# Block maxima and context statistics in the first self-attention, and a new order of work in the 8-dim attentions

**Profile.** The page is one execution under the profiler, slowest core; times in us unless marked ns, Lnnn a source line. Parts: engine busy times, 40 slices in busy tenths (PEclk is TensorE's granted clock), DMA queues, the critical chain, the costliest instruction groups (busy, mean ns, idle before and its releaser), DMA issues.

```text
span 2633.6 us, 41325 instructions
## 1 busy us (share of the span) xinstructions
PE 1938.9 (74%) x15845; PEld 1531.2 (58%) x16008; DVE 1470.7 (56%) x3370; ACT 857.1 (33%) x1571; POOL 403.2 (15%) x291
## 2 busy tenths in 40 slices
PE   4995777667676799997997445749888888857843
PEld 3884666556555566665776333526666665636632
DVE  5775777666665444444664323663535445456666
ACT  2552333411111223323653112324444434323322
POOL 1111111121111100021111341231111111112200
PEclk9997777777887799998997676979888888869965
DMA  9000000100000000001000132000000000000000
GB/s 215 12 0 1 1 0 0 65 1 0 0 0 0 10 1 0 0 1 38 7 5 23 19 85 62 8 0 1 0 0 0 0 0 0 0 5 7 5 1 16
DMA packets 65593, 38.78 MB, mean 15 GB/s; under 512 B 20119, under 2 KB 61031, under 8 KB 65255
## 3 DMA queue, kind: packets, MB, share of 16 engines
q1 hardware_dynamic: 63975, 35.03, 5.5%
q0 software_dynamic: 1536, 2.62, 0.5%
HBM read 34.23 MB, written 5.51 MB: 15 GB/s over the span
## 4 chain that ended last, share of the span: by engine, by line
PE 53%; DVE 26%; ACT 10%; issue 6%; POOL 2%; SPq 2%; DMA 1%; DVEq 1%; ACTq 0%; POOLq 0%
PE RING L881 5%; PE PS L2198 5%; PE PTP L1451 4%; PE RING L2198 3%; PE OPS L252 3%; PE RING L1435 3%; PE PTP L2198 3%; PE RING L235 2%; PE PS L1439 2%; PE TPS L2198 2%; PE PS L191 2%; SPq L770 2%; PE OPS L2198 2%; PE PS L198 1%; PE PTP L171 1%
## 5 line engine op out<-in xcount | busy, mean ns | idle before, releaser
L391 POOL TENSOR_TENSOR work_arena<-work_arena,rs 128x1024 f32<-128x1024 f32 (+1 forms) x64 | 107.9, 1687 | 766.6 <-DVE rs L368 592.3
L1488 ACT ACTIVATE work_arena<-RING,QS 112x512 f32<-112x512 f32 x128 | 88.0, 687 | 224.4 <-PE PS L1439 224.4
L252 PE MATMUL OPS<-arena_b,work_arena 128*128 128x128 f32 x896 | 141.0, 324 | 23.4 <-ACT work_arena L306 21.6
L252 PEld LDWEIGHTS OPS<-arena_b,work_arena 128*128 128x128 f32 x896 | 130.8, 233 | 44.9 <-ACT work_arena L306 30.3
L1525 DVE SCALAR_TENSOR_TENSOR work_arena<-PS,QS,work_arena 112x512 f32<-112x512 f32 x128 | 95.8, 751 | 98.6 <-ACT work_arena L1488 98.4
L881 PE MATMUL RING<-xT,arena_b 128*128 128x128 f32 x1024 | 140.6, 296 | 4.8 <-ACT xT L283 3.6
L881 PEld LDWEIGHTS RING<-xT,arena_b 128*128 128x128 f32 x1024 | 133.6, 211 | 8.7 <-ACT xT L283 5.4
L1435 PE MATMUL RING<-work_arena,arena_a 128*112 128x512 bf16 x384 | 108.7, 393 | 29.5 <-DVE work_arena L1525 18.4
L2529 POOL TENSOR_TENSOR arena_b<-work_arena,arena_b 128x256 f32<-128x256 f32 x64 | 54.9, 883 | 479.5 <-ACT work_arena L2340 479.5
L1451 PEld LDWEIGHTS PTP<-arena_a,work_arena 112*128 112x128 f32 x1024 | 118.6, 192 | 2.8
L1451 PE MATMUL PTP<-arena_a,work_arena 112*128 112x128 f32 x1024 | 118.9, 275 | 0.0
(11 more groups left out here) (477 smaller groups left out, 4588.0 us busy)
## 6 DMA issues: line engine op xcount, KB each, us to landing
arena_a<-in_L_ffn_w SPq DMA_DIRECT2D x2, 1792.0 KB, 21.3
cx<-in_ctx SPq DMA_DIRECT2D x48, 64.0 KB, 1.7
expert_rows<-in_const_zeros SPq DMA_DIRECT2D x1, 2048.0 KB, 18.0
arena_b<-in_L_ffn_experts_inter SPq DMA_DIRECT2D x1, 2048.0 KB, 10.4
arena_a<-in_L_ffn_experts_out SPq DMA_DIRECT2D x8, 256.0 KB, 4.7
work_arena<-expert_rows SPq DMA_DIRECT2D x8, 256.0 KB, 4.9
arena_a<-in_L_ffn_w SPq DMA_DIRECT2D x8, 224.0 KB, 7.4
arena_b<-in_L_xattn_W_fused SPq DMA_DIRECT2D x1, 1088.0 KB, 5.4
```

The costliest lines, as they stand in the source:

```text
L252: ins = p.matmul(m.OPS[:, 0:128], l, r, start=(k == 0), stop=(k == len(mats) - 1))
L391: g.tensor_tensor(Pv, Pv, bk(rs), ALU.mult).then_inc(ev["probs"].sem, 1)
L1488: s.activation(m.SG[0:kf, c % 2, :], src, ACT.Silu, scale=scales[0][0:kf, 4 * e + c:4 * e + c + 1])\
```

**Timings so far.**

| what | value |
|---|---|
| time, median of 3 runs | 2630.78 us (2626.75 to 2633.23) |
| profiled execution, its own time | 2635.45 us |
| its span | 2633.6 us |
| TensorE busy (PE) | 1938.9 us, 74% |
| VectorE busy (DVE) | 1470.7 us, 56% |
| ScalarE busy (ACT) | 857.1 us, 33% |
| chain that ended last | PE 53%, DVE 26%, ACT 10%, issue 6% |
| layer-0 self-attention | 35.8 to 226.5 us |
| layer-0 cross-attention | 240.8 to 495 us |
| layer-2 attention | 1592 to 1735.7 us |
| layer-3 attention | 2335 to 2530 us |

**Computes.**

```python
# x: (32, 64, 128); ctx_1024: (32, 64, 128)
x = x + tanh(g_xattn[0]) * L0_xattn(layernorm(x), ctx, ...)   # self-attention, then cross-attention
x = x + tanh(g_ffn[0])   * L0_ffn(...)    # weights quantised in blocks of 128: one scale and
                                          # one bound for each block, from its maximum and minimum
...
def _L2_xattn_ref(x, context, Wq, bq, Wk, bk, Wv, bv, Wo, bo):      # 16 heads of 8 dims
    q = x @ Wq.T + bq
    k = context @ Wk.T + bk
    v = context @ Wv.T + bv
    scores = einsum('bhtd,bhcd->bhtc', q, k) / sqrt(8)
    out = einsum('bhtc,bhcd->bhtd', softmax(scores), v)
    return out.reshape(B, T, D) @ Wo.T + bo
...
def _L3_xattn_ref(...):    # 16 heads of 8 dims; K and V by one of 8 weight matrices for each
    ...                    # key row; a mask is added to the scores before the softmax
```

**Change tried.** In layer 0 the maxima and minima of the weight blocks are computed in the self-attention, eight blocks a tile in tiles 2 to 15, together with the context's statistics (`block_bounds`). The scales are then computed for all 112 blocks at once (`block_scales`), and the cross-attention keeps only the scaling and clipping of the blocks (`clip_blocks`). In `narrow_attention` a step begins with the scores of tile n + 1, the three projections are of tile n + 3 and stand together, the input is turned for tile n + 4 and loaded and normalised for tile n + 5; queries, split keys and values have more buffers, and the three projections and the head outputs have ranges of RING of their own. In layer 2 the value bias goes through the output projection once, so that ScalarE spreads the values in both layers.

```diff
@@ -418,27 +418,29 @@
     ev = m.ev
     used = ["xn", "x_turned", "xT", "piece0", "piece1", "piece2", "kept0", "kept1", "kept2", "heads_split",
             "scores", "shifted", "exped", "p_turned", "pT", "pv", "o_scaled", "o_turned", "oT", "out", "done"] + list(a.extra)
-    q_bank, k_bank, v_bank = m.RING[:, 0:512], m.RING[:, 512:1024], m.TPS[:, 256:512]
+    heads = m.RING[:, 0:256].rearrange("q (c y) -> q c y", y=32)
+    q_bank, k_bank, v_bank = m.RING[:, 512:640], m.RING[:, 640:768], m.RING[:, 768:896]
     PSv = m.PS[:, :].rearrange("q (p c k) -> q c p k", p=2, c=8)
     mx = m.mx[:, 0:16].rearrange("q (c p) -> q c p", p=2)
     rs = m.rs[:, 0:16].rearrange("q (c p) -> q c p", p=2)
-    heads = q_bank[:, 0:256].rearrange("q (c y) -> q c y", y=32)
-    o_bank = m.OPS[:, 256:384]
+    o_bank = m.RING[:, 256:384]
+    AHEAD, BEHIND = 5, 1
     def steps(eng, own, step):
-        def static(n):
-            step(n, n % 2, [0 <= n + k < NT for k in range(3)] + [0 <= n - 1 < NT])
+        def one(n, u, inside):
+            step(n, u, {k: inside or 0 <= n + k < NT for k in range(-BEHIND, AHEAD + 1)})
             if own:
                 own.restart()
-        for n in range(-2, 2):
...
+        first, last = 2, NT - AHEAD - 1
+        rounds = (last - first + 1) // 4
+        for n in range(-AHEAD, first):
+            one(n, n % 4, False)
+        with eng.Fori(0, rounds) as i:
+            for k in range(4):
+                one(4 * i + first + k, (first + k) % 4, True)
+        for n in range(first + 4 * rounds, NT + BEHIND):
+            one(n, n % 4, False)
     def prob(v):
         return m.PROB2[:, v * 1024:v * 1024 + 1024].rearrange("q (c p k) -> q c p k", c=8, p=2)
@@ -450,120 +452,137 @@
         at = ((2 * u + b) * 8 + c) * 32
         return m.VP[:, at:at + 18]
-    def spread_v(put, bank, u):
+    def keep_v(s, u):
         for b in range(2):
             for h in range(2):
                 at = (2 * u + b) * 256 + 8 * h
                 dst = m.VP[64 * h:64 * h + 64, at:at + 256].rearrange("p (c x) -> p c x", c=8)[:, :, 0:8]
-                ins = put(dst, bank[64 * b:64 * b + 64, 64 * h:64 * h + 64].rearrange("p (c x) -> p c x", c=8), h, b)
+                ins = s.activation(dst, v_bank[64 * b:64 * b + 64, 64 * h:64 * h + 64].rearrange("p (c x) -> p c x", c=8),
+                                   ACT.Copy)
         return ins
     def pe(p):
+        def values(t, u):
+            p.wait_ge(ev["pT"].sem, ev["pT"].base + t + 1)
+            p.wait_ge(ev["kept2"].sem, ev["kept2"].base + t + 1)
+            if some(t):
+                p.wait_ge(ev["oT"].sem, ev["oT"].base + t)
...
+        def output(t):
+            p.wait_ge(ev["oT"].sem, ev["oT"].base + t + 1)
+            if some(t):
+                p.wait_ge(ev["done"].sem, ev["done"].base + t)
+            p.matmul(m.OPS[:, 0:128], m.ident[:, :], a.bias, start=True, stop=False)
+            p.matmul(m.OPS[:, 0:128], m.OT1[:, :], a.w_out, start=False, stop=True).then_inc(ev["out"].sem, 1)
+        def projections(t, u):
+            p.wait_ge(ev["xT"].sem, ev["xT"].base + t + 1)
+            if some(t):
+                p.wait_ge(ev["kept2"].sem, ev["kept2"].base + t)
+            for w in a.pieces[1].get("needs", []):
+                p.wait_ge(ev[w].sem, ev[w].base + t + 1)
+            a.pieces[0]["pe"](p, q_bank, t, u).then_inc(ev["piece0"].sem, 1)
+            a.pieces[1]["pe"](p, k_bank, t, u).then_inc(ev["piece1"].sem, 1)
+            a.pieces[2]["pe"](p, v_bank, t, u).then_inc(ev["piece2"].sem, 1)
+        def scores(t, w):
+            if some(t):
+                p.wait_ge(ev["shifted"].sem, ev["shifted"].base + t)
+            p.wait_ge(ev["kept0"].sem, ev["kept0"].base + t + 1)
+            p.wait_ge(ev["heads_split"].sem, ev["heads_split"].base + t + 1)
+            m.hold(p)
...
+        def turn_input(t, u):
+            p.wait_ge(ev["xn"].sem, ev["xn"].base + t + 1)
+            p.wait_ge(m.cx_loaded[u], a.cx_base + 8 * t - 8 * u + 16)
+            if some(t):
+                p.wait_ge(ev["xT"].sem, ev["xT"].base + t)
...
+        def turn_output(t):
+            p.wait_ge(ev["o_scaled"].sem, ev["o_scaled"].base + t + 1)
+            p.transpose(o_bank, m.O[:, :], m.ident[:, :]).then_inc(ev["o_turned"].sem, 1)
+        def turn_probs(t, u):
+            p.wait_ge(ev["exped"].sem, ev["exped"].base + t + 1)
+            if some(t):
+                p.wait_ge(ev["pT"].sem, ev["pT"].base + t)
...
+            ins.then_inc(ev["p_turned"].sem, 1)
         def step(n, u, on):
+            if on[1]:
+                scores(n + 1, (u + 1) % 2)
             if on[0]:
...
+                turn_probs(n, u % 2)
             if on[3]:
-                t = n - 1
...
+                projections(n + 3, (u + 3) % 2)
+            if on[4]:
+                turn_input(n + 4, u % 2)
             if on[0]:
-                p.wait_ge(ev["pT"].sem, ev["pT"].base + n + 1)
...
+                values(n, u)
+            if on[-1]:
+                output(n - 1)
             if on[0]:
-                p.wait_ge(ev["o_scaled"].sem, ev["o_scaled"].base + n + 1)
...
+                turn_output(n)
         steps(p, None, step)
     def act(s):
+        def keep_qk(t, w):
+            s.wait_ge(ev["piece2"].sem, ev["piece2"].base + t + 1)
+            if some(t - 1):
+                s.wait_ge(ev["scores"].sem, ev["scores"].base + t - 1)
+            s.activation(m.QB[:, w, :], q_bank, ACT.Copy if a.q_bias is None else ACT.Identity,
+                         bias=0.0 if a.q_bias is None else a.q_bias).then_inc(ev["kept0"].sem, 1)
+            if some(t):
+                s.wait_ge(ev["heads_split"].sem, ev["heads_split"].base + t)
+            a.pieces[1]["act"](s, k_bank).then_inc(ev["kept1"].sem, 1)
+        def exponential(t, w):
+            s.wait_ge(ev["shifted"].sem, ev["shifted"].base + t + 1)
+            pr = m.PROB2[:, w * 1024:w * 1024 + 1024]
+            s.activation(pr, pr, ACT.Exp, scale=a.scale).then_inc(ev["exped"].sem, 1)
         def step(n, u, on):
             if on[0]:
                 s.wait_ge(ev["p_turned"].sem, ev["p_turned"].base + n + 1)
+                if some(n):
+                    s.wait_ge(ev["pv"].sem, ev["pv"].base + n)
                 s.activation(m.PT8[:, :, :], m.PTP[:, :].rearrange("p (c q) -> p c q", c=8), ACT.Copy)\
                     .then_inc(ev["pT"].sem, 1)
-            if on[2]:
-                t = n + 2
-                s.wait_ge(ev["x_turned"].sem, ev["x_turned"].base + t + 1)
+            if on[1] and a.dve_front:
+                exponential(n + 1, (u + 1) % 2)
+            if on[3]:
+                keep_qk(n + 3, (u + 3) % 2)
+            if on[1] and not a.dve_front:
+                exponential(n + 1, (u + 1) % 2)
+            if on[4]:
+                s.wait_ge(ev["x_turned"].sem, ev["x_turned"].base + n + 5)
                 s.activation(m.cT[:, :], m.TPS[:, 128:256], ACT.Copy)
                 s.activation(m.xT[:, :], m.TPS[:, 0:128], ACT.Copy).then_inc(ev["xT"].sem, 1)
-                s.wait_ge(ev["piece0"].sem, ev["piece0"].base + t + 1)
...
+            if on[3]:
+                if some(n):
+                    s.wait_ge(ev["pv"].sem, ev["pv"].base + n)
+                keep_v(s, (u + 3) % 4).then_inc(ev["kept2"].sem, 1)
             if on[0]:
                 s.wait_ge(ev["o_turned"].sem, ev["o_turned"].base + n + 1)
                 s.activation(m.OT1[:, :], o_bank, ACT.Copy).then_inc(ev["oT"].sem, 1)
-            if on[2] and "act" in a.pieces[2]:
-                s.wait_ge(ev["piece2"].sem, ev["piece2"].base + n + 3)
-                a.pieces[2]["act"](s, spread_v, v_bank, u).then_inc(ev["kept2"].sem, 1)
         steps(s, None, step)
     def dve(v):
@@ -571,26 +590,13 @@
         v.memset(m.VP[:, :], 0.0).then_inc(own.sem, own.one())
         v.wait_ge(own.sem, own.n)
         for h in range(2):
-            v.memset(m.VP[64 * h:64 * h + 64, 0:1024].rearrange("p (c x) -> p c x", x=32)[:, :, 16 + h], 1.0)\
+            v.memset(m.VP[64 * h:64 * h + 64, 0:2048].rearrange("p (c x) -> p c x", x=32)[:, :, 16 + h], 1.0)\
                 .then_inc(own.sem, own.one())
         own.restart()
         def step(n, u, on):
-            if on[2]:
...
             if on[1]:
-                t, pr = n + 1, prob(1 - u)
+                t, pr = n + 1, prob((u + 1) % 2)
                 v.wait_ge(ev["scores"].sem, ev["scores"].base + t + 1)
                 if some(t - 1):
                     v.wait_ge(ev["p_turned"].sem, ev["p_turned"].base + t - 1)
@@ -608,9 +614,19 @@
                 v.tensor_tensor(m.O[:, :].rearrange("q (h c x) -> q c h x", h=2, c=8),
                                 heads[:, :, 0:16].rearrange("q c (h x) -> q c h x", h=2),
                                 rs.unsqueeze(3).to_broadcast([128, 8, 2, 8]), ALU.mult).then_inc(ev["o_scaled"].sem, 1)
-            if on[2] and "dve" in a.pieces[2]:
-                v.wait_ge(ev["piece2"].sem, ev["piece2"].base + n + 3)
```

(125 more changed lines are left out.)

120 lines of the change are left out of this document (20 added, 100 removed).

**Estimate beforehand.** TensorE was taken to bound the self-attention, VectorE's serial chain the cross-attention, and a chain through TensorE, ScalarE and VectorE the 8-dim attentions. Terms -58 - 1 + 20 - 24 - 28 = -91 us gave 2540 us, range 2495 to 2585 us.

**Outcome.** New time over old: 0.9744, so faster.

The kernel after takes 2563.31 us (median of 4 runs, 2555.13 to 2567.26), the kernel before 2629.16 us (4 runs): a ratio of 0.9744, with a 95% interval of 0.9723 to 0.9766. The profiled executions differ by 73.4 us (2635.45 and 2562.07 us), their spans by 73.5 us (2633.6 and 2560.1 us); that is 7.5 us more than the medians differ, mostly because the profiled execution of the kernel before lies 6.3 us above its median. TensorE's mean granted clock went from 0.839 to 0.852.

A forecast was written before the change was run, and what follows sets the result against it.

The forecast's parts named there:

- The cross-attention: Layer-0 cross-attention: two reductions and eight small operations a tile leave VectorE's serial chain, 3.6 us in 16 tiles, -58 us.
- The self-attention: Layer-0 self-attention: added reductions make VectorE's round about 12.2 us, longer than TensorE's 10.9, for 14 tiles, +20 us.
- the statistics behind it: Statistics before the cross-attention: 16 passes over the context go (3 us), eight batched operations come (2 us), -1 us.
- the strongest way to a slower end: Self-attention: idled TensorE's clock falls to half, stage grows 90 us or more, 8-dim gains nothing: about 2665 us; slower 0.04.
- The layer-2 attention: Layer 2: from about 8.5 us a tile to TensorE's remaining turn of about 6.5 us, less a longer fill, -24 us.
- the longer fill: Layer-2 and layer-3 attentions: a longer fill gives back some 8 us in each.
- The layer-3 attention: Layer 3: from 10.6 us a tile to VectorE and TensorE about 8.4 us each, less a longer fill, -28 us.
- the prefetched projections: 8-dim attentions: prefetching takes ScalarE's evictions out of the chain; -24 us in layer 2 and -28 us in layer 3.

**Why the prediction was right in direction and in total, and wrong in its terms.**

The forecast was 2540 us, 90 us less than before, in a range of 2495 to 2585 us; measured were 2563.31 us, 66 us less. Of its terms two promised too much (by 25 us in the cross-attention, 14 us in layer 3), and two erred the other way (12 us each in the self-attention and in layer 2). With 3 us lost elsewhere the stages of the profiled executions sum to -73.5 us, where the forecast had -91 us. So the total came out as near as it did partly by luck: 39 us of error one way met 24 us the other way.

- **The cross-attention: forecast -58 us, measured -33.4 us. This is the step that failed.** It said that 3.6 us a tile of reductions and small operations go, "all on the chain". They did go. But the two reductions had also stood between the softmax reciprocal and the scaling of the weight blocks, while GpSimd multiplied the probabilities for 1.9 us. Without them the scaling starts together with that multiplication, one of its seven operations is held until GpSimd ends, and the group takes 3.11 us instead of 1.46 us (3.01 us in four of the 16 tiles): 26 us in all. Some 22 us of them are the hold. The rest, 0.34 us in 12 tiles, remains where nothing is held, and goes with more register operations in VectorE's queue (14 instead of 6 a tile), as each scaling now reads its scalars at an offset of its own in a table; no run tested that part by itself. Three runs show the hold: with GpSimd's multiplication in this stage cut to an eighth the group took 1.80 us and the kernel 2539.31 us, 24 us less; with the scaling moved ahead of the sum its group took 1.45 us, the multiplication being whole; with two unused reductions of 1.08 us put ahead of the scaling no operation lasted over 290 ns, the group took 1.80 us, and 34 us of added work cost only 10 us.
- The Trainium skill's page "SBUF — State Buffer", section "Who interferes with whom", states that VectorE and GpSimd share one pair of ports as an exclusive lock, which a `tensor_scalar` can need in its two-port modes and an operation with two inputs in SBUF needs beside a GpSimd operation that reads SBUF, while a `tensor_reduce` on trn2 never does. By that rule the traces agree: the scaling (a `tensor_scalar`) was held for up to 1924 ns and the masked-context operations (two inputs in SBUF) for up to 1751 ns, and the reductions kept their 1.08 and 1.22 us.
- **The self-attention: forecast +20 us, less 1 us for the statistics behind it; measured +7.0 us.** That VectorE would overtake TensorE was right: the round went from 10.86 us to 11.3 and 11.7 us in turn. The forecast had put it at 12.2 us, 0.7 us too long. What it left out is that the added reductions work as a shield: the normalisation, which had lasted 0.95 and 1.27 us in turn beside GpSimd's multiplication, now takes 0.35 us, some 0.8 us less in the mean. TensorE's clock did not fall (0.96 before, 0.97 after), so the danger that was named as the strongest way to a slower end did not come.
- **The layer-2 attention: forecast -24 us, measured -35.6 us.** The mechanism was right, three sizes were not: the round before was put at 8.5 us and was 7.8 us in the mean, TensorE's turn was put at 6.5 us and the rounds measured 5.4 to 5.6 us for the most part, and the longer fill, put at 8 us, cost nothing here: the first softmax maximum stands 26.5 us behind its mark and stood 28.3 us behind it.
- **The layer-3 attention: forecast -28 us, measured -14.3 us.** The round measured 8.9 us against 8.4 us, and the fill grew by 11.4 us against 8 us. Both come in part from the same hold: with GpSimd's splitting of the keys cut to an eighth in this layer the round was 8.3 us, the fill 4.6 us shorter and the stage 13.3 us shorter; the kernel took 2554.16 us, 9.2 us less.
- **What the new order needs.** The prediction credited the prefetched projections with the gain of the 8-dim attentions, and one run supports that the new order of TensorE's step does not carry it alone. The scores moved first without the deeper prefetch made the kernel 66 us slower than before (2694.93 us), as they wait for the keys that GpSimd splits in 1.9 us after a late projection, and as TensorE's granted clock fell to 0.64 in layer 2. What separate banks, depth without the new order, or the spreading of the values on ScalarE give by themselves was not tried.

The main cause of the measured 66 us is thus twofold: the prefetched order of the 8-dim attentions gives some 44 us (2606.93 us without it, 2563.31 us with it), and the block maxima taken out of the cross-attention's serial chain give some 22 us net (2629.22 us to 2606.93 us). By the traces these are 33.4 us won in the cross-attention, less 7.0 us paid in the self-attention; their sum of 26 us lies within the interval of the run with the layer-0 part alone (14 to 27 us). Another 22 to 24 us were lost to the hold between VectorE and GpSimd in the cross-attention.

**What to carry to other kernels.**

Before an operation is taken out of VectorE's queue, look at what runs on GpSimd at that moment and which operation moves up beside it: a reduction beside a GpSimd operation costs its own time, a `tensor_scalar` beside it can cost GpSimd's whole operation. Read the longest duration of a group and not only its mean or median, since 1924 ns beside a median of 274 ns names the hold at once. And when work is moved within a step, follow the loop through every engine: moving the scaling into waits of 1.3 to 2.5 us lifted the hold and still lost 9 us, since the sum that GpSimd waited for came later, which left the steady rounds at 13.6 us and made the first and last ones longer.

**What the runs showed of the hardware.**

- A VectorE operation that meets a running GpSimd multiplication of 128x1024 elements (1.90 us) can be held for nearly all of it: 1924 ns for a scaling of 128x128 that takes 274 ns otherwise, 1751 ns for one with two inputs in SBUF that takes 280 ns. In a group of seven (3.11 us, and 1.80 us where nothing is held) one operation is held beside each GpSimd operation. In the layer-3 attention, where a shorter part of the GpSimd operation is left when VectorE comes, the steady rounds show 0.80 to 0.87 us.
- Reductions beside the same multiplication are not lengthened: 1.07 and 1.08 us over 7 blocks, 1.21 and 1.22 us over 8, where a sum over as many elements takes 1.22 us with GpSimd idle.
- Seven scaling operations follow each other at 0.2 us when VectorE's queue has one register operation or less to do for each, and at 0.25 us when it has two (1.46 and 1.80 us for the seven). Where the group came while the queue had run ahead, with the scaling moved into the wait for the exponential, seven took 1.45 us in spite of the two.
- Idle time of TensorE is paid for twice in the layer-2 attention. With the scores waiting for the split keys (1.34 us in the round shown), the stage had 16.3 us more idle time, its granted clock was 0.64 instead of 0.81, and the same 976 matmul records took 28.6 us longer (a tile's scores 1.99 us instead of 1.09 us).
